# Layer 0 sequence by sequence, its gate and up weights quantised between the key groups, and three PSUM banks for the first expert tiles

## The edit

Own block: its two tiles are normalised on VectorE, transposed and copied first. The other 14 tiles are normalised on ScalarE in groups of one sequence (blocks 1 to 3, 4 to 7), keys and scores are formed for sequence 0 first, and VectorE rotates keys straight from PSUM, all eight products. The gate and up weights are quantised together (768 columns) between the key groups, with all their scaling on GpSimd, which also rescales xq and scales the first hidden values. The cosine and sine of the first half are loaded before WGU, and the first three attention matrices before the other two. ScalarE and TensorE take the work of layer 0 in the new order. In layer 1, expert tiles 0 to 8 rotate through three banks, and the values V0 are copied after tile 3 instead of tile 1. Removed lines of the longer runs are left out where the listing above shows them.

```diff
-CHUNK_TILES = [[(i, t) for i in (2 * n, 2 * n + 1) for t in range(SEQS)] for n in range(CHUNKS)]
-DVE_TILES = (2, 1, 1, 0)
+GROUPS = [[(1, 0), (2, 0), (3, 0)], [(4, 0), (5, 0), (6, 0), (7, 0)], [(1, 1), (2, 1), (3, 1)], [(4, 1), (5, 1), (6, 1), (7, 1)]]
...
-        XT_SLOTS = (R0[:, 0:512], R0[:, 512:1024], R1[:, 0:512], R1[:, 512:1024])
-        K_SLOTS = (HH[:, 512:1024], YY[:, 0:512], R0[:, 0:512], R0[:, 512:1024])
+        XT_SLOTS = (R0[:, 0:384], R0[:, 512:1024], YY[:, 0:384], YY[:, 512:1024])
+        K_SLOTS = (HH[:, 512:1024], R0[:, 0:512], R0[:, 512:1024], YY[:, 0:512])
...
-        H = [HH[:, 0:512], HH[:, 512:1024]]
+        H = [HH[:, 0:256], HH[:, 512:768], YY[:, 512:768]]
...
+        def hidden_slot(f):
+            return H[f % 3 if f < THREE else f % 2]
...
+            sp.dma_start(ROPE[:, :, 0:HALF], rope[:, :, 0:HALF]).then_inc(rope_in[0], 16)
             sp.dma_start(WGU_ALL[:, :].rearrange("p (n c k) -> p n c k", n=2, c=3), w_gate_up).then_inc(wgu_in, 16)
-            sp.dma_start(ROPE[:, :, 0:HALF], rope[:, :, 0:HALF]).then_inc(rope_in[0], 16)
...
+            bgu, bd = slice(0, 6 * D // BLK), slice(0, FF0 // BLK)
+
+            fp4_rescaled(xq[:, :], q_x, slice(0, SEQS * D // BLK), xq_rounded, xq_ready)
...
-            sine(0)
-            fp4_scaled(up, q_w, bu, wup_inv, wup_mult)
-            sine(1)
-            fp4_rescaled(up, q_w, bu, wup_rounded, wup_quant)
-
+            fp4_scaled(WGU_ALL[:, :], q_w, bgu, wgu_inv, wgu_mult)
+            fp4_rescaled(WGU_ALL[:, :], q_w, bgu, wgu_rounded, wgu_quant)
             fp4_scaled(WD[:, :], q_d, bd, wd_inv, wd_mult)
             fp4_rescaled(WD[:, :], q_d, bd, wd_rounded, wd_quant)
+            fp4_scaled(sg[:, 0, :], q_h, bd, h0_inv, h_scaled)
...
-            act.dma_start(WA[:, :, :], w_attn0).then_inc(wa_in, 16)
+            act.dma_start(WA[:, 0:3, :], w_attn0[:, 0:3, :]).then_inc(wa_in, 16)
             act.dma_start(ROPE[:, :, HALF:SEQ], rope[:, :, HALF:SEQ]).then_inc(rope_in[1], 16)
+            act.dma_start(WA[:, 4:6, :], w_attn0[:, 4:6, :]).then_inc(wvo_in, 16)
...
-            normalise(0)
+            normalise(1, 0)
+            act.wait_ge(xnT_done, 1)
+            sc.activation(XNT[:, :, 0, :], by_seq(YY[:, 512:768]), ACT.Copy).then_inc(xnT_ready, 1)
+            normalise(2, 0)
+            normalise(3, 0)
             copy_xnT(0)
-            normalise(1)
             raised(q_x, xq[:, :], slice(0, SEQS * D), xq_scaled, 1, xq_abs)
+            for i in range(4, 8):
+                normalise(i, 0)
             copy_xnT(1)
-            copy_keys(0)
-            normalise(2)
+            for i in range(1, 4):
+                normalise(i, 1)
             copy_xnT(2)
-            copy_keys(1)
-            normalise(3)
-            raised(q_w, WGU_ALL[:, 3 * D:6 * D], slice(3 * D, 6 * D), wup_mult, 1, wup_abs)
+            for i in range(4, 8):
+                normalise(i, 1)
             copy_xnT(3)
-            raised(q_w, WGU_ALL[:, 0:3 * D], slice(0, 3 * D), wgate_mult, 1, wgate_abs)
-            act.wait_ge(wvo_done, 1)
-            sc.activation(WVO[:, :], YY[:, 896:1024], ACT.Copy).then_inc(wvo_ready, 1)
+            raised(q_w, WGU_ALL[:, :], slice(0, 6 * D), wgu_mult, 1, wgu_abs)
             act.wait_ge(xqT_done, 1)
             sc.activation(xqT[:, :, :].rearrange("p t k -> p (t k)"), YY[:, 512:768], ACT.Copy).then_inc(xqT_copied, 1)
-
-
-            raised(q_d, WD[:, :], slice(0, FF0), wd_mult, 1, wd_abs)
-            for k, n in enumerate((1, 0)):
-                act.wait_ge(wguT_done, k + 1)
-                sc.activation(WGUT[:, n, :], YY[:, n * 512:n * 512 + FF0], ACT.Copy).then_inc(wguT_copied, 1)
+            sc.activation(WVO[:, :], YY[:, 768:896], ACT.Copy).then_inc(wvo_ready, 1)
...
             exp_scores(0, 0)
-            raised(q_h, sg[:, 0, :], slice(0, FF0), h_scaled, 1, h_abs)
             exp_scores(0, 1)
+            for n in range(2):
+                act.wait_ge(wguT_done, n + 1)
+                sc.activation(WGUT[:, n, :], R0[:, n * 512:n * 512 + FF0], ACT.Copy).then_inc(wguT_copied, 1)
             copy_pT(0)
             copy_pT1(0)
+            raised(q_d, WD[:, :], slice(0, FF0), wd_mult, 1, wd_abs)
+            gate(0)
+            gate(1)
+            exp_scores(1, 0)
+            raised(q_h, sg[:, 0, :], slice(0, FF0), h_scaled, 1, h_abs)
+            exp_scores(1, 1)
             act.wait_ge(wdT_done, 1)
             sc.activation(WDT[:, 0:2, :].rearrange("p c d -> p (c d)"), YY[:, D:3 * D], ACT.Copy).then_inc(wdT_copied, 1)
             sc.activation(WDT[0:96, 2, :], YY[0:96, 3 * D:4 * D], ACT.Copy).then_inc(wdT_copied, 1)
-            exp_scores(1, 0)
-            exp_scores(1, 1)
             copy_at(0)
...
-                sc.activation(HT_SLOTS[f % 8], H[f % 2][:, 0:2 * P], ACT.Gelu, bias=B1[:, f:f + 1]).then_inc(hT_ready, 1)
-                if f == 1:
+                sc.activation(HT_SLOTS[f % 8], hidden_slot(f), ACT.Gelu, bias=B1[:, f:f + 1]).then_inc(hT_ready, 1)
+                if f == 3:
...
             moments(0, statistics(0))
...
+            shift(0)
+            for t in range(SEQS):
+                v.tensor_scalar(XN[:, 0, t, :], X[:, 0, t, :], mv[:, t, 0:1], rstd[:, t:t + 1], ALU.subtract, ALU.mult).then_inc(xn_dve, 1)
             own, a = XN[:, 0, :, :].rearrange("p t d -> p (t d)"), xq[:, :]
             b, e = slice(0, SEQS * D // BLK), slice(0, SEQS * D)
             dve.wait_ge(xn_dve, 2)
             k = mark(block_max(q_x, own, b))
...
+            s1 = statistics(1)
             need(k)
             k = mark(block_scale(q_x, b))
...
+            moments(1, s1)
             need(k)
...
+            link(block_inverse(q_x, b))
             times(q_x, 2, a, own, b).then_inc(xq_scaled, 1)
+            s2 = statistics(2)
+            shift(1)
             moments(2, s2)
...
+            s3 = statistics(3)
+            shift(2)
             moments(3, s3)
             dve.wait_ge(xq_abs, 1)
...
+            link(round_on(q_x, a, e))
+            round_off(q_x, a, e).then_inc(xq_rounded, 1)
+            shift(3)
             dve.wait_ge(q_done, 1)
             dve.wait_ge(rope_in[0], 16)
             Q = HH[:, 0:512].rearrange("p (m t k) -> p m t k", m=2, t=SEQS)
             for m in range(2):
                 v.tensor_tensor(QP[:, 1, m, :, :], Q[:, m, :, :], ROPE[:, 1 - m, 0:P].unsqueeze(1).broadcast_to([P, SEQS, P]),
                                 ALU.mult).then_inc(q_prod, 1)
...
+            def turned(t, h):
+                dve.wait_ge(k_done, 2 * t + h + 1)
+                dve.wait_ge(rope_in[h], 16)
+                cols = slice(h * HALF, h * HALF + HALF)
+                for m, dst in enumerate((KC, KS)):
+                    v.tensor_tensor(dst[:, t, cols], K_SLOTS[2 * t + h], ROPE[:, m, cols], ALU.mult).then_inc(kcs_ready, 1)
             def half_max(t, h):
...
+                dve.wait_ge(scores_done, 2 * t + h + 1)
                 return mark(v.tensor_reduce(smax[:, t, h:h + 1], S_SLOTS[t][:, h * 512:h * 512 + 512], axis=X_AX, op=ALU.max))
             def row_max(t, step):
                 need(step)
                 v.tensor_scalar(nmax[:, t:t + 1], smax[:, t, 0:1], smax[:, t, 1:2], -SCALE0, ALU.max, ALU.mult).then_inc(nmax_ready, 1)
+            gate_up, egu, bgu = WGU_ALL[:, :], slice(0, 6 * D), slice(0, 6 * D // BLK)
+            bw, ew = slice(0, FF0 // BLK), slice(0, FF0)
+            turned(0, 0)
+            dve.wait_ge(wgu_in, 16)
+            link(block_max(q_w, gate_up, bgu))
+            link(block_scale(q_w, bgu))
+            block_inverse(q_w, bgu).then_inc(wgu_inv, 1)
+            turned(0, 1)
+            half_max(0, 0)
+            dve.wait_ge(wgu_abs, 1)
+            link(round_on(q_w, gate_up, egu))
+            round_off(q_w, gate_up, egu).then_inc(wgu_rounded, 1)
+            km = half_max(0, 1)
+            row_max(0, km)
+            turned(1, 0)
+            dve.wait_ge(wd_in, 16)
+            link(block_max(q_d, WD[:, :], bw))
+            link(block_scale(q_d, bw))
+            block_inverse(q_d, bw).then_inc(wd_inv, 1)
+            turned(1, 1)
             dve.wait_ge(wd_abs, 1)
...
+            link(round_on(q_d, WD[:, :], ew))
+            round_off(q_d, WD[:, :], ew).then_inc(wd_rounded, 1)
             half_max(1, 0)
...
...
+            need(twice_scale(0))
+            block_inverse(q_h, b[0]).then_inc(h0_inv, 1)
             km = half_max(1, 1)
...
             row_max(1, km)
...
             need(silu(1))
             times_up(1)
             dve.wait_ge(h_read, 2)
             k1 = mark(block_inverse(q_h, b[1]))
             need(kr)
             kr = mark(v.reciprocal(rinv[:, 0:1], rall[:, 0:1]))
+            dve.wait_ge(h_abs, 1)
+            k0 = mark(round_on(q_h, sg[:, 0, :], e[0]))
             need(k1)
             times(q_h, 2, sg[:, 1, :], sg[:, 1, :], b[1]).then_inc(h_scaled, 1)
+            need(k0)
+            link(round_off(q_h, sg[:, 0, :], e[0]))
```

(158 more changed lines are left out.)

44 lines of the change are left out of this document (removed).

## What the kernel has to compute

```python
xn = layernorm(x)                                   # 2 sequences x 1024 positions x 128
q, k, v = xn @ wq.T, xn @ wk.T, xn @ wv.T; q, k = rope(q), rope(k)
s = softmax(q @ k.T / sqrt(128)) @ v @ wo.T
# fq: per 16 values, scale = max(max|a| / 6, 1e-12); a / scale rounded to 0, .5, 1, 1.5, 2, 3, 4, 6; times scale
h = silu(fq(xn) @ fq(w_gate).T) * (fq(xn) @ fq(w_up).T)     # 352 hidden
x = x + s * silu(fq(h) @ fq(w_down).T)
# layer 1: a fast weight memory, 16 heads of 64; its recurrence has two steps, sequence 0 and then sequence 1, at every position
xn = layernorm(x)
s = layernorm(xn + fast_weight_memory(xn @ w_qkvb.T) @ w_o.T) * g + b
f = sum over the top 2 of 4 experts: (gelu(xn @ W1 + b1) @ W2 + b2) * router weight
x = x + s * silu(f)
```

## Baseline

| what | us |
|---|---|
| median of 3 runs | 91.06 (89.84 to 93.17) |
| the profiled execution | 89.6 |
| its span on core 1, the slowest | 87.8 |
| spans of the eight cores | 84.8 to 87.8 |
| busy in the span: TensorE, VectorE, ScalarE, GpSimd | 68.7, 65.6, 43.0, 27.9 |

### Its profile

How to read it: one execution, slowest core, us unless ns; L and a number is a source line. 1 busy time by engine, 2 the same in 40 slices (tenths; PEclk the granted TensorE clock), 3 DMA queues, 4 the chain that set the end, 5 groups by cost and what they waited for, 6 DMA issues and landing times.

```text
span 87.8 us, 1101 instructions; the slowest of 8 cores (84.8 to 87.8 us)
## 1 busy us (share of the span) xinstructions
PE 68.7 (78%) x337; PEld 47.8 (54%) x337; DVE 65.6 (75%) x194; ACT 43.0 (49%) x95; POOL 27.9 (32%) x36
## 2 busy tenths in 40 slices
PE   3990056976787899989968989999799689999900
PEld 3970025443242455489955434445599578979800
DVE  0051399899999999799482679999999999700980
ACT  0033049078950520889615699998852533471020
POOL 4004052596925402000030100599992050200200
PEclk9999999999999999999999999999999999999995
DMA  0879999998999400000000000000000000000001
GB/s 5 203 100 160 362 379 258 270 274 248 328 336 305 153 0 0 0 11 0 0 0 0 0 0 0 0 0 0 0 7 0 0 0 4 0 0 0 0 26 33
DMA packets 3501, 7.60 MB, mean 87 GB/s; under 512 B 420, under 2 KB 936, under 8 KB 3368
## 3 DMA queue, kind: packets, MB, share of 16 engines
q1 hardware_dynamic: 2712, 5.97, 22.2%
q10 hardware_dynamic: 784, 1.57, 8.3%
HBM read 7.41 MB, written 0.13 MB: 86 GB/s over the span
## 4 chain that ended last, share of the span: by engine, by line
PE 37%; DVE 34%; DMA 10%; ACT 8%; issue 5%; POOL 1%; ACTq 1%; DVEq 0%
DMA X<-in_x 10%; PE R L1128 8%; PE HH L1169 6%; DVE KCS L666 5%; PE R L1211 5%; PE YY L1183 4%; PE HH L1128 2%; PE YY L1128 2%; DVE smax L705 2%; PE R L1091 2%; PE R L1204 2%; ACT XNT L505 2%; PE YY L1110 2%; DVE st L551 2%; DVE WGU L596 2%
## 5 line engine op out<-in xcount | busy, mean ns | idle before, releaser
L326 POOL TENSOR_TENSOR PRT<-KCS 128x1024 f32<-128x1024 f32 x4 | 9.4, 2360 | 5.2 <-DVE eq L846 5.2
L551 DVE BATCH_NORM_STATS2 st<-X 128x6 f32<-128x128 f32 x16 | 3.5, 276 | 8.6 <-DMA X<-in_x 8.6
L1169 PE MATMUL HH<-x1T,W 128*128 128x256 f32 x32 | 9.4, 390 | 0.7 <-ACT hT L512 0.7
L1019 PE MATMUL R<-ident,XN_ROPE 128*128 128x128 f32 x16 | 4.0, 337 | 5.7 <-DVE XN_ROPE L574 5.5
L277 POOL TENSOR_TENSOR rstd<-ve,minus_half 128x4 f32<-128x4 f32 x4 | 4.3, 1065 | 12.1 <-DVE ve L566 12.1
L1019 PEld LDWEIGHTS R<-ident,XN_ROPE 128*128 128x128 f32 x16 | 2.4, 163 | 9.5 <-DVE XN_ROPE L574 6.4
L1128 PE MATMUL R<-WB,x1T 128*128 128x512 f32 x16 | 7.2, 592 | 0.0
L376 ACT ACTIVATE XN_ROPE<-X,nmr,rstd 128x128 f32<-128x128 f32 x12 | 5.0, 486 | 4.4 <-DVE nmr L571 4.4
L512 ACT ACTIVATE hT<-HH,B 128x256 f32<-128x256 f32 x8 | 3.6, 477 | 6.0 <-PE HH L1169 4.2
L321 POOL TENSOR_TENSOR rstd<-ve,minus_half 128x1 f32<-128x1 f32 x2 | 1.3, 667 | 15.8 <-DVE ve L782 15.8
L1169 PEld LDWEIGHTS HH<-x1T,W 128*128 128x128 f32 x32 | 5.0, 190 | 2.4 <-ACT hT L512 1.5
(11 more groups left out here) (239 smaller groups left out, 175.8 us busy)
## 6 DMA issues: line engine op xcount, KB each, us to landing
WB<-in_w_qkvb SPq DMA_DIRECT2D x1, 1546.0 KB, 17.4
W<-in_w SPq DMA_DIRECT2D x1, 1024.0 KB, 19.7
X<-in_x ACTq DMA_DIRECT2D x2, 256.0 KB, 9.1
XN_ROPE<-in_rope SPq DMA_DIRECT2D x1, 512.0 KB, 12.1
XN_ROPE<-in_rope ACTq DMA_DIRECT2D x1, 512.0 KB, 17.9
WO<-in_w_o SPq DMA_DIRECT2D x1, 512.0 KB, 19.8
WGU<-in_w_gate_up SPq DMA_DIRECT2D x1, 384.0 KB, 9.0
WA<-in_w_attn ACTq DMA_DIRECT2D x1, 384.0 KB, 10.8
```

Source lines behind the costliest of these rows:

```text
L326: gp.tensor_tensor(PD[:, n, :], F[:, f0, :], F[:, f1, :], ALU.mult).then_inc(prod_ready, 1)
L551: return v.bn_stats(st[:, col, :], X[:, col // 2, col % 2, :])
L1019: last = tr(XT_SLOTS[n][:, (2 * t + i) * P:(2 * t + i + 1) * P], XN[:, 2 * n + i, t, :], ident[:, :])
L1169: mm(H[f % 2][:, 0:2 * P], W1[:, f * P:(f + 1) * P], x1T[:, :, :].rearrange("p t k -> p (t k)"), start=True, stop=True).then_inc(mlp1_done, 1)
```

## Forecast, written ahead of the run

VectorE was nine tenths or more busy from 17.6 to 35.1 us, its rounding waiting for ScalarE and GpSimd. From 91.06 us, 4.3 was added for late weights, 1.3 and 0.9 taken off: 93.2 us, range 88.8 to 95.8.

## Timing with the edit

Slower: a run takes 13.5% more time than it did.

The changed kernel takes 102.84 us (median of 4 runs, 102.27 to 104.06), where the kernel before took 92.12 beside it: a ratio of 1.135, with an interval of 1.113 to 1.157. The profiled executions are 103.14 us after and 89.6 before.

The account below looks back on a forecast made before the run.

Parts of the forecast that it names:

- a pair of score matmuls at 1.9 us: TensorE, layer 0: the first score pair, put ahead of the last group's transposes, takes 1.9 us as in the trace before.
- the end of the last transposed copy at 26.4 us: Layer 0: the last transposed group's copy, which ended at 24.46 us before, ends at 26.4 behind the first score pair.
- the quantised weights, put at 31.5: Gate weights: raising (about 0.9), two roundings (1.9) and GpSimd's rescaling (2.3) make them ready at 31.5 us, +2.7 on 28.80.
- the gate product, put 4.3 us later than before: Layer 0 feed-forward: weights 2.7 us later and TensorE work before the gate product 1.6 more, so gated hidden values 4.3 later.
- about 3.7 was counted: TensorE between quantised weights and gate product: transposes, a score pair and eight probability transposes, about 3.7 us against 2.15 before.
- Weights tied to the end of the transposes: Layer 0: ScalarE raises all 768 weight columns only after the last transposed group; part of the 4.3 us delay.
- GpSimd's rescaling of all 768 weight columns: Gate and up weights on GpSimd: twice the 384 columns that took 1.17 us, so 2.3 us.
- 1.3 us given back by the early first sequence and the lighter VectorE: Layer 0: first sequence's exponentials and copies finish early, no longer sharing ScalarE with the second's, and VectorE is lighter: 1.3 us back.
- 0.9 us from the third bank and the later copy: Expert layer: the 0.92 us copy of values leaves its place between second and third gelu, giving back about 0.9 us.
- A lighter VectorE: Layer 0: two gate-weight scalings and one activation scaling leave VectorE; counted within the 1.3 us given back.

## Afterwards

### Why the prediction was wrong

The change makes the kernel 1.135 times slower, about 103 us; 93.2 was predicted, with a range up to 95.8. The direction was right and the size was not.

**The main cause, which the prediction did not have, is TensorE's clock.** Every matmul of the sum was priced at its duration in the trace before, so the sum took for granted that the clock stays where it was. The step that failed is the one that took a pair of score matmuls at 1.9 us and put the end of the last transposed copy at 26.4 us: on the slowest core the pair took 3.6 and the copy ended at 29.54. The steps behind it inherited that and lost more at the lower level: the quantised weights, put at 31.5, came at 33.82, and the gate product, put 4.3 us later than before, came 8.1 later (39.02 against 30.95), 5.2 behind the weights where about 3.7 was counted. The granted clock stood at 0.5, the lower level of 1.2 GHz, from 9 to 28 us, and each key matmul took 2.07 us instead of 1.12. Both kernels come to the q products, after a wait for data, at the lower level. In the kernel before, q products, first keys, the second transposes and one product follow without a gap of note from 12.5 to 17.5 us, and the clock was back at its upper level between 16.3 and 19.5 us on all eight cores. TensorE on its core 0:
```profile
12.47 2.08 PE L1030 MATMUL HH<-XNT,WA 128*128 128x256 f32 x4 [1.96 <-DMA WA<-in_w_attn]
14.34 1.91 PE L1024 MATMUL HH<-XNT,WA 128*128 128x512 f32 x2
16.05 1.06 PE L1019 MATMUL R<-ident,XN_ROPE 128*128 128x128 f32 x4
16.90 0.64 PE L1034 MATMUL YY<-WA 128*128 128x128 f32 x2
17.80 1.12 PE L1024 MATMUL YY<-XNT,WA 128*128 128x512 f32 x2 [0.26 <-ACT XNT L381]
```
In the changed one, ScalarE's copies and normalisations leave gaps between them (0.58, 0.13 and 0.69 us from 14.8 to 19.4 us on the slowest core), and the clock stays down for another 10 us:
```profile
12.10 2.08 PE L978 MATMUL HH<-XNT,WA 128*128 128x256 f32 x4 [2.78 <-DMA WA<-in_w_attn]
13.97 0.85 PE L957 MATMUL R<-ident,XN_ROPE 128*128 128x128 f32 x3
15.39 2.08 PE L962 MATMUL HH<-XNT,WA 128*128 128x512 f32 x2 [0.58 <-ACT XNT L379]
17.60 1.11 PE L957 MATMUL R<-ident,XN_ROPE 128*128 128x128 f32 x4
19.40 2.07 PE L962 MATMUL R<-XNT,WA 128*128 128x512 f32 x2 [0.69 <-ACT XNT L379]
```
With nine useless transposes in those gaps, and nothing else changed, the clock was back by the second keys on all eight cores, and the kernel took 96.6 us instead of 102.8. Whether it was the closed gaps or the added work that brought the clock back is not told apart. The gaps don't fix the outcome by themselves either: one of the changed kernel's eight cores had the same gaps, and its clock rose at 18.6 us. The Trainium skill, "TensorE: Matmul & The Clock Gate", Part 1, says that "the default state is throttled, and activity releases the throttle"; the traces agree: 2.07 us for the keys with the gaps, 1.12 with the gaps filled.

**The clock counted on two more stretches.** TensorE waits for quantised weights near 32 us and for hidden values near 46 (3.41 us on the slowest core), and the clock fell to 0.66 from 35 to 40 us and to 0.79 from 45 to 52. Filling both waits as well took 2.9 us off the stretch from the last transposes to the second x1n (32.62 to 29.74), and all cores but one stayed at 0.99 or 1.00. From about 62 us on, six cores of the profiled execution stood at about 0.81, a third level: by medians of eight cores the stretch from the second x1n to the last matmul is 35.5 us against 32.0 before. That level came with other kernels of this study too, the kernel before among them (in some runs with core means down to 0.83), and no run here shows what brings it, so its 3.5 us are not proven to be the change's.

The sum from the start of the q products to the last matmul, by medians of eight cores: 84.3 us after and 69.0 before, 15.4 more. Of it 4.7 is the low clock before 28 us (the last group of normalised tiles is transposed 15.69 us after the q products, and 10.95 with useless transposes in all of TensorE's long waits), 3.4 the falls up to the second x1n (33.16 against 29.74), 3.8 the level of 0.81 (35.49 against 31.68) and 3.4 the order of the work at full clock (72.37 against 68.95). The q products start 1.2 us earlier, with a smaller first load of matrices. The split is good to about 1 us: another execution with the same fillers up to 28 us gave 4.0 for the first term, and about 0.3 of the last is the fillers' own time on the chain. Three quarters is clock, and still 8.2 of 11.6 us if the level of 0.81 is left aside.

**Weights tied to the end of the transposes: the mechanism was right, its price about 1 us too high at full clock.** The changed kernel finishes quantising the gate and up weights only behind the last transposed group, and a gate product 4.3 us later was predicted from that. At full clock, from the q products on, it came 3.3 later (19.98 against 16.68) and the first hidden values 3.7. One term explains most of the excess: GpSimd's rescaling of all 768 weight columns was put at 2.3 us, twice the 1.17 of 384 columns, and took 1.49 in one instruction. Part of what remains is the order on TensorE and ScalarE: with the last transposes ahead of the first scores and the down weights raised earlier, 0.9 us of the first hidden values' delay came back.

**1.3 us given back by the early first sequence and the lighter VectorE: wrong.** The prediction took 1.3 us off because the first sequence's exponentials are done early and VectorE has less to do. At full clock the second x1n is 3.8 us late, as late as the hidden values; nothing was given back. The chain at full clock runs through the hidden values of both sequences, and an early attention of the first is worth nothing while they are late.

**0.9 us from the third bank and the later copy: wrong.** The copy of the values stood between two gelus on the chain, and three banks with the copy two tiles later were to save its 0.92 us. With this part alone the kernel before took 1.005 times as long (0.995 to 1.015). The copy did leave the chain, and the stretch from the second x1n to the last matmul became 0.3 us shorter (31.74 against 32.03 by medians of eight cores), but a second chain was right behind it, VectorE's sums for the first sequence's heads. A wait that ends the idle time of an engine is worth only its distance to the next one.

**A lighter VectorE: no gain.** Its busy time fell from 65.6 to 62.2 us, but it now waits for TensorE and ScalarE, 3.83 us in one place. In the kernel before VectorE was full and hid the low clock: with its early waits filled the first keys ran at full clock on seven cores, and from VectorE's first statistics of the last tiles to the gate product the median core took 16.3 us, as without them. The change took work off the engine that bound the stretch and put more of the chain on TensorE, whose clock fell where it waited.

### What to carry to other kernels

Before a reordering is priced by durations from a trace, look at where TensorE works without a gap and ask whether the new order breaks that stretch; if it does, price the matmuls at both clock levels. Where several short waits of TensorE follow a long one, a few useless transposes in them are a cheap test, and here nine of them were worth 6 us. Work taken off a full engine pays only if the chain that then binds isn't longer than what was saved.

### What the runs showed of the hardware

- The low clock can outlast a long stretch in which TensorE has only short gaps. On seven of the changed kernel's eight cores it stood from about 9 us to between 25.8 and 28.7 us, with the longest gap after the q products at 0.7 us or less. With nine transposes in the first three of these gaps it was back at 14 to 19 us on all eight, though the longer wait before them (2.52 us on core 0) stayed. One core of the eight came back at 18.6 us without them.
- The granted clock in the profile isn't always the one that the array had. On core 0 of the kernel before it reads 1.00 from 12 to 17 us, but its q products and first keys took 2.08 and 1.91 us, the durations of the lower level; on core 2 of the changed kernel it reads 1.00 until 30 us and three key matmuls took 2.07. On these cores the trace holds no clock event before 17.8 and 28.0 us. The durations tell the level.
- With all waits filled, TensorE was busy for 85% of the span and the clock stood at 0.97 to 1.00 on all eight cores in the profiled execution. The Trainium skill, "TensorE: Matmul & The Clock Gate", Part 1, says that a die goes to 13/16 once three of its cores run dense matmuls. The 0.81 of other executions is that level (13/16 is 0.8125), but here four cores on each die, busy at that share, did not bring it; the measurement decides, and what does bring it stays open.
